# First experts written out on TensorE with W2's split reordered, and a second attention's setup in another order with early fetches of y

## The diff under test

In the first experts, TensorE's program is written out for all 37 slot pairs where a loop ran over 33 of them, and the expert number of the next product is loaded after the first of the parts of the product before it. ScalarE makes all of W2's high chunks before the first tile's relu; VectorE makes the low chunks in another order with the first tiles' work. In the second attention's setup the keys' spread comes ahead of the last two value products, Wq is centred after the keys are placed, and its high part is copied after 12 of ScalarE's bank copies. The fetches of y for the first 4 token tiles are issued during the setup, and the buffer and its semaphores live on from there.

```diff
--- before.py
+++ after.py
@@ -1200,25 +1200,35 @@
                     last = pe.transpose(x_ps[:, b, k * P:(k + 1) * P], xg[:, b, k * P:(k + 1) * P], ident[:])
                 last.then_inc(x_turned, 1)
 
-            def hidden(i, b):
-                e = expert(pe, i, b, 0)
+            def expert_of(at, d):
+
+                return expert(pe, *at, d) if at is not None and has(*at, d) else None
+
+            def hidden(i, b, e):
+
                 wait(pe, xT_lo_ready, i, b, 0)
                 wait(pe, h_ready, i, b, -2)
                 for k in range(KC):
+                    if k == 1:
+                        of_output = expert_of((i, b), -2)
                     at = slice(k * P, (k + 1) * P)
                     last = product(h_ps[:, b, :], xT_hi[:, b, at], xT_lo[:, b, at], w1_hi[:, k, e, :], w1_lo[:, k, e, :],
                                    k == 0, k == KC - 1)
                 last.then_inc(h_done, 1)
-
-            def output(i, b):
-                e = expert(pe, i, b, -2)
+                return of_output
+
+            def output(i, b, e, behind):
+
                 wait(pe, hT_lo_ready, i, b, -2)
                 wait(pe, y_ready, i, b, -4)
                 for j in range(HC):
+                    if j == 1:
+                        of_hidden = expert_of(behind, 0)
                     at = slice(j * P, (j + 1) * P)
                     last = product(y_ps[:, b, 0:D], hT_hi[:, b, at], hT_lo[:, b, at], w2_hi[:, j, e, :], w2_lo[:, j, e, :],
                                    j == 0, j == HC - 1)
                 last.then_inc(y_done, 1)
+                return of_hidden
 
             def turn_h(i, b):
                 wait(pe, h_ready, i, b, 0)
@@ -1228,29 +1238,23 @@
                     last = pe.transpose(hT_ps[:, b, at], h_sb[:, at], ident[:])
                 last.then_inc(h_turned, 1)
 
-            def slot(i, b):
-                if has(i, b, 0):
-                    hidden(i, b)
-                if has(i, b, -2):
-                    output(i, b)
-                if has(i, b, 0):
-                    turn_h(i, b)
-                if has(i, b, 2):
-                    turn_x(i + 1, b)
+            def slots(pairs):
+
+                run = [(i, b) for i in pairs for b in range(2)]
+                e = expert_of(run[0], 0)
+                for (i, b), behind in zip(run, run[1:] + [None]):
+                    of_output = expert_of((i, b), -2) if not has(i, b, 0) else hidden(i, b, e)
+                    e = output(i, b, of_output, behind) if has(i, b, -2) else expert_of(behind, 0)
+                    if has(i, b, 0):
+                        turn_h(i, b)
+                    if has(i, b, 2):
+                        turn_x(i + 1, b)
 
             for b in range(2):
                 turn_x(0, b)
-            for b in range(2):
-                slot(0, b)
+            slots([0])
             pe.wait_ge(w2_lo_ready, w.CHUNKS)
-            for b in range(2):
-                slot(1, b)
-            with pe.Fori(2, PAIRS - 1) as i:
-                for b in range(2):
-                    slot(i, b)
-            for i in (PAIRS - 1, PAIRS):
-                for b in range(2):
-                    slot(i, b)
+            slots(range(1, PAIRS + 1))
 
         @block.scalar
         def _(act):
@@ -1284,10 +1288,10 @@
             for b in range(2):
                 take_x(0, b, 0)
                 high_chunk(act, w, 3 + b)
-            slot(0, 0)
             for q in range(5, 8):
                 high_chunk(act, w, q)
-            slot(0, 1)
+            for b in range(2):
+                slot(0, b)
             with act.Fori(1, PAIRS - 1) as i:
                 for b in range(2):
                     slot(i, b)
@@ -1322,11 +1326,13 @@
                 dve.tensor_tensor(xT_lo[:, at, :], x_ps[:, at, 0:KC * P], xT_hi[:, at, :].bitcast(F32), ALU.subtract
                                   ).then_inc(xT_lo_ready, 1)
 
-            def slot(i, b, between=()):
+            def lows(first, last):
+                for q in range(first, last):
+                    low_chunk(dve, w, q).then_inc(w2_lo_ready, 1)
+
+            def slot(i, b):
                 if has(i, b, 0):
                     copy_h(i, b)
-                for q in between:
-                    low_chunk(dve, w, q).then_inc(w2_lo_ready, 1)
                 if has(i, b, 1):
                     low_x(i, b, 1)
                 if has(i, b, -1):
@@ -1334,11 +1340,16 @@
                 if has(i, b, -2):
                     add(i, b)
 
-            for q in range(3):
-                low_chunk(dve, w, q).then_inc(w2_lo_ready, 1)
+            lows(0, 3)
             low_x(0, 0, 0)
-            slot(0, 0, (3, 4))
-            slot(0, 1, (5, 6, 7))
+            lows(3, 4)
+            low_x(0, 0, 1)
+            lows(4, 5)
+            copy_h(0, 0)
+            lows(5, 8)
+            low_h(0, 1)
+            copy_h(0, 1)
+            low_x(0, 1, 1)
             dve.wait_ge(b2_in, 16)
             for b in range(2):
                 slot(1, b)
@@ -1393,6 +1404,17 @@
         gq2, betaq2 = sb("gq2", [P, 1]), sb("betaq2", [P, 1])
         b_in = sem("b_in")
         setup_chain, dve_chain = sem("setup_chain"), sem("dve_chain")
+        YR = 4
+        yg = sb("yg", [P, YR, K0, D])
+        gathered = [sem(f"gathered{b}") for b in range(YR)]
+
+        def gather_y(pool, n, t):
+
+            i = TB * n + t
+            for j in range(K0):
+                pool.indirect_dma_start(yg[:, t % YR, j, :], None, y0_dram,
+                                        bass.IndirectOffsetOnAxis(ap=r0.slot[j][:, i:i + 1], axis=0)
+                                        ).then_inc(gathered[t % YR], 16)
 
         with ExitStack() as c2:
             def sb2(name, shape, dt=F32):
@@ -1460,6 +1482,8 @@
                                    pattern=[[-1, G * P]], channel_multiplier=HD).then_inc(consts_ready, 1)
                 pool.memset(v_pairs[:], 0.0).then_inc(consts_ready, 1)
                 pool.memset(k_pairs[:], 0.0).then_inc(consts_ready, 1)
+                for t in range(YR):
+                    gather_y(pool, 0, t)
 
             @block.tensor
             def _(pe):
@@ -1506,8 +1530,8 @@
                                     last = pe.matmul(o_ps[32 * q:32 * q + 32, i % 2, at], v_pairs[:, n, g, P:WIDE],
                                                      wo[:, g, :], start=True, stop=True)
                         last.then_inc(vwo_done, 1)
-                        if 1 <= i < G - 1:
-                            spread_rstd(i + 1)
+                        if i < G - 2:
+                            spread_rstd(i + 2)
 
                 def spread_rstd(g):
                     if g >= 2:
@@ -1520,15 +1544,17 @@
                         square_sums(g - 1)
                 of_values(0)
                 square_sums(G - 1)
-                for g in range(1, G):
+                for g in range(1, G - 2):
+                    of_values(g)
+                pe.wait_ge(rstd_ready, 1)
+                spread_rstd(0)
+                spread_rstd(1)
+                for g in range(G - 2, G):
                     of_values(g)
                 pe.wait_ge(b_in, 16 * 9)
                 for k in range(KC):
                     last = pe.transpose(gate_ps[:, k * E:(k + 1) * E], gate_rows[:, k * P:(k + 1) * P], ident[0:E, 0:E])
                 last.then_inc(vwo_done, 1)
-                pe.wait_ge(rstd_ready, 1)
-                spread_rstd(0)
-                spread_rstd(1)
                 pe.wait_ge(v_placed, PAIR * G)
                 pe.wait_ge(a1.wk_in, 48)
                 for n in range(NB):
@@ -1550,10 +1576,11 @@
                                  ).then_inc(v_placed, 1)
                 act.wait_ge(vwo_done, 1)
                 act.copy(gate_sb[:, :, :].rearrange("p k e -> p (k e)"), gate_ps[:, 0:KC * E])
-                act.wait_ge(wq_centred, 1)
-                act.copy(wq_hi[:], wq[:]).then_inc(wq_hi_ready, 1)
                 for i in range(BANKS * NB):
                     n, b = divmod(i, BANKS)
+                    if i == BANKS * 5 // 2:
+                        act.wait_ge(wq_centred, 1)
+                        act.copy(wq_hi[:], wq[:]).then_inc(wq_hi_ready, 1)
                     act.wait_ge(vwo_done, i + 2)
                     act.copy(vwo[:, n, 2 * b:2 * b + 2, :].rearrange("p j d -> p (j d)"), o_ps[:, i % 2, :]
                              ).then_inc(vwo_taken, 1)
@@ -1569,9 +1596,6 @@
                 link(dve.tensor_scalar(var[:], var_ps[0:HEADS, 0:NS], 1.0 / HD, EPS, ALU.mult, ALU.add))
                 rsqrt(dve, chain, rstd[:], var[:], tmp[:])
                 dve.sem_inc(rstd_ready, 1)
-                dve.wait_ge(a1.wk_in, 48)
-                centre(dve, chain, wq, means, HD)
-                dve.sem_inc(wq_centred, 1)
                 dve.wait_ge(k_taken, G)
                 dve.wait_ge(b_in, 16 * 9)
                 dve.wait_ge(consts_ready, HEADS_READY + 2)
@@ -1587,6 +1611,9 @@
```

(17 more changed lines are left out.)

## The computation

```python
# x: (4, 1024, 256), ctx: (4, 77, 256), float32
x = x + xattn0(layernorm(x), ctx)
x = x + ffn0(layernorm(x))          # 8 experts, H = 512, top 2
x = x + xattn1(layernorm(x), ctx)   # 16 heads of 64
x = x + ffn1(layernorm(x))          # 8 experts, DFF = 1024, top 1, capacity

def ffn0(x):
    gate = top2_normalised(softmax(x @ gate_w))
    h = relu(einsum('btd,edh->beth', x, W1) + b1)
    y = einsum('beth,ehd->betd', h, W2) + b2
    return einsum('bte,betd->btd', gate, y)

def xattn1(q_in, ctx):
    q, k, v = layernorm_heads(q_in @ Wq), layernorm_heads(ctx @ Wk), heads(ctx @ Wv)
    return merge(softmax(q @ k.T / 8) @ v) @ Wo + bo
```

## The kernel as it stood

| what | value |
|---|---|
| median of 3 runs | 1447.7 us (1446.84 to 1452.31) |
| the profiled execution's own time | 1444.28 us |
| its span in the profile | 1442.6 us |
| TensorE (PE) busy | 1225.5 us, 85% |
| VectorE (DVE) busy | 883.6 us, 61% |
| ScalarE (ACT) busy | 701.8 us, 49% |
| GpSimd (POOL) busy | 576.2 us, 40% |

### Profiler output for the unedited kernel

How to read it: one execution, slowest core, us unless ns; L and a number is a source line. 1 busy time by engine, 2 the same in 40 slices (tenths; PEclk the granted TensorE clock), 3 DMA queues, 4 the chain that set the end, 5 groups by cost and what they waited for, 6 DMA issues and landing times. The chain is left out here.

```text
span 1442.6 us, 24286 instructions
## 1 busy us (share of the span) xinstructions
PE 1225.5 (85%) x7069; PEld 984.1 (68%) x7070; DVE 883.6 (61%) x1720; ACT 701.8 (49%) x1519; POOL 576.2 (40%) x577
## 2 busy tenths in 40 slices
PE   5788898247999999989379999999999359999996
PEld 3234354226787878845268888888888249999996
DVE  4775744785555555534268878778875366666663
ACT  2423332014555555533246666666665216655562
POOL 2251100111222222130657888888877443323321
PEclk9998998657999999997689999999999659999999
DMA  5400000511222222230101111111111444333300
GB/s 166 122 1 30 0 29 30 175 44 42 67 65 65 65 65 65 58 103 1 33 19 36 53 56 56 56 56 56 56 41 45 157 141 156 120 109 115 112 14 7
DMA packets 75593, 96.98 MB, mean 67 GB/s; under 512 B 17883, under 2 KB 62555, under 8 KB 75263
## 3 DMA queue, kind: packets, MB, share of 16 engines
q1 hardware_dynamic: 63039, 63.63, 13.5%
q0 software_dynamic: 11648, 32.14, 7.5%
q10 hardware_dynamic: 832, 0.26, 0.1%
HBM read 65.66 MB, written 31.46 MB: 67 GB/s over the span
## 5 line engine op out<-in xcount | busy, mean ns | idle before, releaser
L1184 POOL DMA_INDIRECT a_space<-xn_scratch,r_token x72 | 69.8, 970 | 256.6 <-PE e_x_ps L1200 219.6
L1702 POOL TENSOR_TENSOR a1m_rstd<-a1m_var,a1m_power 128x18 f32<-128x18 f32 x39 | 126.6, 3247 | 70.8 <-DVE a1m_var L2005 70.8
L1804 PE MATMUL a_y_ps<-arena,a1m_eT 128*128 128x256 f32 x640 | 145.0, 382 | 0.0
L1270 ACT ACTIVATE e_h_relu<-e_hT_ps,e_b_now 128x128 f32<-128x128 f32 x288 | 82.1, 368 | 124.7 <-PE e_hT_ps L1228 120.1
L1304 DVE COPY e_h<-e_h_ps 128x512 f32<-128x512 f32 x72 | 49.8, 692 | 139.1 <-PE e_h_ps L1194 135.8
L1804 PEld LDWEIGHTS a_y_ps<-arena,a1m_eT 128*128 128x128 f32 x640 | 120.3, 192 | 15.3
L1690 POOL TENSOR_TENSOR a1m_e_n<-a1m_e,a1m_rsum 128x616 f32<-128x616 f32 (+2 forms) x96 | 108.7, 1159 | 0.2 <-issue 0.2
L2223 POOL DMA_INDIRECT out_dram<-e_y,e_target x40 | 42.9, 1073 | 160.1 <-DVE e_y L2401 160.1
L2245 PE MATMUL e_y_ps<-e_w_hi,e_hT_hi 128*128 128x256 f32 x320 | 91.9, 287 | 12.8 <-DVE e_hT_lo L2382 12.8
L530 ACT ACTIVATE a0m_e<-a_scores_ps,a0m_nmx 128x1024 f32<-128x1024 f32 x40 | 44.6, 1115 | 113.0 <-DVE a0m_nmx L606 113.0
L2382 DVE TENSOR_TENSOR e_hT_lo<-e_h,e_hT_hi 128x320 fp32r<-128x320 f32 x128 | 62.6, 495 | 46.1 <-ACT e_hT_hi L2313 46.1
(11 more groups left out here) (302 smaller groups left out, 3488.2 us busy)
## 6 DMA issues: line engine op xcount, KB each, us to landing
x_sb<-in_L_ffn_w_dram SPq DMA_DIRECT2D x16, 1024.0 KB, 6.6
y_scratch<-a_space SPq DMA_DIRECT2D x72, 128.0 KB, 1.7
arena<-in_L_ffn_W_dram SPq DMA_DIRECT2D x2, 2048.0 KB, 10.5
xn_scratch<-a0m_xn SPq DMA_DIRECT2D x4, 1024.0 KB, 4.5
e_w<-in_L_ffn_W_dram SPq DMA_DIRECT2D x4, 1024.0 KB, 9.1
xm_scratch<-a1m_xn SPq DMA_DIRECT2D x32, 128.0 KB, 1.7
xm_scratch<-x_sb SPq DMA_DIRECT2D x32, 128.0 KB
out_dram<-x_sb SPq DMA_DIRECT2D x32, 128.0 KB
```

What stands on the lines that cost most here:

```text
L1184: pool.indirect_dma_start(xg[:, b, :], None, xn_dram, bass.IndirectOffsetOnAxis(ap=r.token[:, t:t + 1], axis=0)).then_inc(gathered[b], 16)
L1270: act.activation(h_relu[:, at], hT_ps[:, b, at], ACT.Relu, bias=b1_now[:, b, j:j + 1]).then_inc(relu_ready, 1)
L1702: pool.tensor_tensor(rstd[:, b, :], var[:, b, :], power[:], ALU.pow).then_inc(rstd_ready, 1)
L1804: last = pe.matmul(y_ps[:, t % 2, 0:D], eT[:, j, :], vwo[:, n, j, :], start=(j == 0), stop=(j == JT - 1))
```

## On the chip

The kernel now needs 4.1% less time.

| | before | after |
|---|---|---|
| median, same chip | 1448.6 us | 1390.06 us (1388.54 to 1391.59) |
| ratio | 1 | 0.9593 (0.9568 to 0.9617) |
| span in the profile | 1442.6 us | 1389.9 us |

The kernel became 58.5 us faster by the medians and 52.7 us by the two profiled spans; the forecast was 1414 us, with 1400 to 1430 as its range. The kernel before varies more from run to run (1446.84 to 1452.31 us there), and its profiled execution, at 1444.28 us, was faster than all of these.

What follows compares the result with a forecast made beforehand. TensorE was taken to set the pace in the first experts, with all pieces on the path as stages follow one another. Savings of 15.5 + 5 + 4 + 6 + 4 = 34.5 us gave about 1414 us, range 1400 to 1430.

Steps and rivals of the forecast that it cites:

- the price of the loop: First experts, TensorE: writing the loop out saves 0.47 us for each of its 33 passes, 15.5 us.
- The early loads: First experts, TensorE: fetching expert numbers between matmuls takes 5 us off, less than 0.1 us a tile.
- That it ends slower only if straight code reaches TensorE less fast: First experts: 0.7 us a tile over 72 tiles would cost 50 us, about 1464 us; chance of slower 0.03.
- The start of the third tile: Start of first experts: with W2's high parts ahead and tile 1's x earlier, about 4 us earlier.
- The wait of the second attention's first combine for its fetch of y: Second attention: fetching four tiles during the setup removes nearly all of a 4.13 us wait, 4 us.
- The second attention's setup: Centring wq later starts the keys' spread earlier; part returns where the copy stands among the banks; 6 us counted.
- the keys' spread to begin about 5 us earlier: Second attention's setup: centring wq later lets the keys' spread begin about 5 us earlier.
- the half clock: Second attention's setup: TensorE's wait for the banks, 1.39 us recorded, was noted as at half clock.

## Review

### Why the prediction was wrong

The direction was right, and so was TensorE as what sets the pace in the first experts; the sum was 34.5 us, where the two profiled spans differ by 52.7 and the medians by 58.5. By the two traces the forecast missed 15.4 of these 18.2 us in the first experts (39.9 measured, 24.5 counted: 15.5 for the loop, 5 for the loads, 4 for the start). The medians differ by 5.8 us more than the spans, as the profiled execution of the kernel before was 4.3 us faster than its median and that of the new kernel 1.5 us slower.

The main cause of the outcome is that TensorE's program in the first experts was written out. With the old program put back and everything else new the kernel took 1424.72 us; with the program written out and the loads of the expert numbers left where they stood before it took 1390.78 us on the same chip: 33.9 us for the writing out alone. A tile (128 slots of one expert) went from 3.75 and 4.22 us by turns to 3.46 us, 0.53 us a tile over the 66 tiles of the loop, or 35 us.

- The step that failed is the price of the loop: 0.47 us in every second tile, 15.5 us, with 5 us more (less than 0.1 us a tile) for loading the expert numbers early. The 0.47 us are what the two kinds of tile differ by, and that difference did go. But the faster tile, of 3.75 us, was taken for nearly full, and it held a hole too: 0.26 us between the turns of x and the first hidden matmul (0.40 us from start to start before, 0.14 after). Writing the loop out alone measured 33.9 us where 15.5 were counted; beyond the 15.5 the tiles lost about 19.5 us (35 - 15.5), where 5 were counted.
- The early loads, given 5 us, are not the cause: in written-out code they give 1 us at most. From the first turn of h (the transposes of the hidden result, one set in every tile) to the last it was 253.3 us with the loads late and 252.3 and 253.7 in two profiles of the new kernel, against 287.0 with the old program. The times, 1390.78 us with the loads late and 1389.03 and 1390.06 in two sets of runs of the new kernel, weigh less, as they were not taken side by side.
- What stood there instead: in the loop TensorE's sequencer, which hands the engine its instructions, worked behind the matmuls. The load of an expert number takes it 0.30 us and the register operation behind it 0.15; the loop added 198 register operations at the waits and 33 branches of 208 ns at the median. The Trainium skill (Advanced Engine Details and Errata, section Control Flow Timing) has about 108 ns for a compare-and-branch; the trace has nearly twice that, and the trace decides. In the tile of 3.75 us the load started at 500.9 us, when the last output product had begun (500.86), and the first hidden matmul came at 501.81, behind the end of the turns. Taking the loop away was enough to close the hole, and moving the loads alone, with the loop kept, gave half: 1407.7 us, 17.0 less than with the old loop and its late loads. The two cures don't add, because either closes the hole at the head of the hidden product. How the loop's cost divides between the register operations and the branch wasn't measured apart.
- That it ends slower only if straight code reaches TensorE less fast: it didn't. In a stretch of 210 us of written-out code TensorE was busy for 210.00. The Trainium skill (Runtime: NRT & Kernel Launch, section Instruction fetch mechanics) describes straight code as fetched ahead in sequence while a taken branch can break this; the trace agrees for straight code.
- The start of the third tile, about 4 us earlier: 4.8 us. The wait of the second attention's first combine for its fetch of y, 4 us: 4.1 us.
- The second attention's setup, 6 us: 7.2 us between the two traces and 8.5 us between two runs on one chip, but by another way than was counted, so the size is in part luck. The forecast took the keys' spread to begin about 5 us earlier. On TensorE it began 24.7 us after the setup's first instruction instead of 25.6, on VectorE 25.6 instead of 28.5, and the bank products began 2.4 us later than before (29.2 instead of 26.9 us). The gain came in the bank products: in the old order they ran at a granted clock of 0.50 for 20 us, in the new order at 1.00, and at the full clock those 20 us would have been about 10.6 (an estimate from one step that took 3.33 us at the lower clock and 1.77 at the full one). The forecast had noted the half clock and given it no time. It also put the half clock on the wait ahead of the banks; the 1.39 us that it read are those of the weight loads, the matmuls waited 0.90 us, and the clock was still full there (1.00 in that stretch).

All of the second attention's part together was worth 13.8 us: with the old one put back behind the new experts the kernel took 1402.87 us beside 1389.03.

### What to carry to other kernels

A loop on an engine that is nearly full is judged by the distance between matmuls at its thinnest place, in every tile and not only where the records mark idle time: compare it with the spacing of the same instructions elsewhere in the row. Count the sequencer's own instructions there (loads into registers, waits with computed values, branches); when they outlast the queued work, writing the loop out or moving the loads can fill the hole, and the two gains overlap: here 33.9 and 17.0 us, each alone, and 1 us at most for the loads once the loop was gone. Where a stretch runs at the lower clock, price the whole stretch at both clocks, and not only the wait ahead of it.

### What was not expected of the hardware

Two loads of a register by TensorE's sequencer with three matmuls between them, 1.0 us apart, cost more than the same loads with six between them, 1.2 us apart or more: the written-out kernel with the hidden product's load late and the output product's early took 1405.38 us, 14.6 us more than with both late, 3.64 us a tile against 3.46.

In the setup's old order TensorE ran 20 us at half the granted clock (0.50 and 0.51), with the old program of the experts and with the new one. Ahead of it the matmuls had waited 0.90 us once and were busy for 3.83 of 5.00 us. In the new order they waited 1.25 us once and were busy for 2.75 of 4.00 us around it, and the clock stayed at 1.00. So the wait alone doesn't explain the fall, and its cause stays open.
